# P.V ahead of the transposes of P in TensorE's slots, with the ring of two banks counted in that order

## What was changed

In a slot that holds P.V, TensorE now issues P.V after the projections and ahead of the transposes of P. `ring_order` lists the entry of P.V in front of that of the transposes, so every later entry's bank and wait follow the new order. What the other engines do in a slot, and in which order, is as before. The part behind the loop over the slots (the end of the last block) keeps its order.

```diff
 def ring_order(slots, x_slots):
     order = []
     for slot in range(slots):
+        if slot in PV_SLOTS:
+            order.append(("pv", PV_SLOTS[slot] - (GROUPS if PV_SLOTS[slot] == GROUPS - 1 else 0)))
         order.append(("turn", slot - LAG))
         if slot in x_slots:
             order.append(("x", x_slots[slot]))
-        if slot in PV_SLOTS:
-            order.append(("pv", PV_SLOTS[slot] - (GROUPS if PV_SLOTS[slot] == GROUPS - 1 else 0)))
     return order
...
+                    if blk.pv(u):
+                        late_by = int(PV_SLOTS[u] == GROUPS - 1)
+                        p_v(blk, PV_SLOTS[u], ring(blk, "pv", PV_SLOTS[u] - late_by * GROUPS), late_by)
                     if not (blk.first and u < LAG):
                         turn(blk, u)
                     if u in blk.x_slots():
...
                         x_turn(ring(blk, "x", t), t, blk.x_no(t) + 1)
-                    if blk.pv(u):
-                        late_by = int(PV_SLOTS[u] == GROUPS - 1)
-                        p_v(blk, PV_SLOTS[u], ring(blk, "pv", PV_SLOTS[u] - late_by * GROUPS), late_by)
```

## What the kernel has to compute

```python
def _L0_xattn_ref(q, k, v, mask, Wq, bq, Wk, bk, Wv, bv, Wo, bo):
    qh, kh, vh = heads(q, Wq, bq), heads(k, Wk, bk), heads(v, Wv, bv)
    scores = jnp.einsum('bhqd,bhkd->bhqk', qh, kh) / math.sqrt(DK)
    scores = jnp.where(mask == 0, jnp.float32(-1000000000.0), scores)
    weights = jax.nn.softmax(scores, axis=-1)
    out = jnp.einsum('bhqk,bhkd->bhqd', weights, vh)
    out = out.transpose(0, 2, 1, 3).reshape(b, -1, H * DK)
    return out @ Wo.T + bo

x = x + _L0_xattn_ref(_layernorm(x), ctx_1024, ctx_1024, mask, ...)
x = x + _L0_ffn_ref(_layernorm(x), W1, b1, W2, b2)
```

## The kernel as it stood

| | |
|---|---|
| time, median of 3 | 1039.55 us (1039.24 to 1039.69) |
| the profiled execution's own time | 1039.47 us |
| its span | 1037.7 us |
| TensorE busy | 1016.8 us (98%) |
| VectorE, ScalarE, GpSimd busy | 732.4, 581.3, 651.3 us |
| TensorE busy between 60 and 440 us | 369.12 of 380 us |
| TensorE's share of the chain that ended last | 87% |
| granted TensorE clock | 1.00 |
| weight loads of P.V, idle before them for VectorE's xT_lo | 3.0 us, 5 times |
| P.V's matmuls (L662) | 256, in 30 slots of the loop over slots and twice behind it, eight records each |

### Its profile

How to read it: one execution, slowest core, us unless ns; L and a number is a source line. 1 busy time by engine, 2 the same in 40 slices (tenths; PEclk the granted TensorE clock), 3 DMA queues, 4 the chain that set the end, 5 groups by cost and what they waited for, 6 DMA issues and landing times.

```text
span 1037.7 us, 19015 instructions
## 1 busy us (share of the span) xinstructions
PE 1016.8 (98%) x5796; PEld 815.3 (79%) x5796; DVE 732.4 (71%) x2074; ACT 581.3 (56%) x1617; POOL 651.3 (63%) x582
## 2 busy tenths in 40 slices
PE   8899999999999899999999999999999999999998
PEld 7677777677777578888888888888888888888887
DVE  7778878688788878567686657687756668545554
ACT  4788988889898754444444443364344354434331
POOL 2576565565686859556586667377755658675630
PEclk9999999999999999999999999999999999999999
DMA  9203232222323252211153131126121216221102
GB/s 308 88 22 93 82 94 84 71 85 87 117 89 103 92 173 81 72 52 61 41 187 118 49 103 53 41 89 220 60 77 47 61 42 193 70 63 60 41 21 81
DMA packets 78546, 92.69 MB, mean 89 GB/s; under 512 B 5360, under 2 KB 43760, under 8 KB 78448
## 3 DMA queue, kind: packets, MB, share of 16 engines
q1 hardware_dynamic: 78016, 91.51, 27.6%
q10 hardware_dynamic: 432, 0.01, 0.0%
HBM read 74.72 MB, written 16.78 MB: 88 GB/s over the span
## 4 chain that ended last, share of the span: by engine, by line
PE 87%; DVE 6%; ACT 4%; issue 2%; DMA 0%; SPq 0%; POOL 0%; DVEq 0%; ACTq 0%
PE bank L591 26%; PE bank L593 25%; PE bank L592 25%; PE bank L649 4%; ACT sc L902 3%; PE bank L638 2%; PE bank L617 2%; PE bank L662 2%; DVE sc L1259 2%; DVE xn L1132 1%; DVE oT_hi L1183 1%; ACT pT L895 0%; DVE xT_lo L1144 0%; DVE xT_hi L1137 0%; DMA wq_raw<-in_wqT 0%
## 5 line engine op out<-in xcount | busy, mean ns | idle before, releaser
L1316 DVE TENSOR_TENSOR res<-bank,res 128x512 f32<-128x512 f32 x256 | 175.6, 688 | 155.6 <-PE bank L593 152.1
L1467 POOL TENSOR_TENSOR sc<-sc,row_inv 128x512 f32<-128x512 f32 x128 | 139.8, 1094 | 112.6 <-DVE row_inv L1248 112.2
L987 ACT ACTIVATE part<-bank,b_col 128x512 f32<-128x512 f32 x128 | 88.0, 688 | 203.3 <-PE bank L593 203.1
L902 ACT ACTIVATE sc<-sc,neg_max 128x128 f32<-128x128 f32 x512 | 198.2, 393 | 6.3 <-DVE neg_max L1259 6.3
L591 PE MATMUL bank<-w_hi,h_lo 128*128 128x512 f32 x512 | 199.8, 390 | 0.1
L593 PE MATMUL bank<-w_hi,h_hi 128*128 128x512 f32 x512 | 199.5, 390 | 0.0
L592 PE MATMUL bank<-w_lo,h_hi 128*128 128x512 f32 x512 | 199.3, 389 | 0.0
L591 PE MATMUL bank<-op_hi,a_lo 128*128 128x512 f32 x448 | 177.0, 395 | 0.9 <-ACT part L987 0.9
L593 PE MATMUL bank<-op_hi,a_hi 128*128 128x512 f32 x448 | 174.7, 390 | 0.0
L592 PE MATMUL bank<-op_lo,a_hi 128*128 128x512 f32 x448 | 174.5, 390 | 0.0
L1001 ACT ACTIVATE h_hi<-part 128x512 fp32r<-128x512 f32 x128 | 81.0, 632 | 143.0 <-DVE part L1293 140.3
(11 more groups left out here) (85 smaller groups left out, 1852.4 us busy)
## 6 DMA issues: line engine op xcount, KB each, us to landing
a_raw<-in_w SPq DMA_DIRECT2D x64, 256.0 KB, 3.1
w_raw<-in_w SPq DMA_DIRECT2D x32, 512.0 KB, 3.6
xn<-in_x SPq DMA_DIRECT2D x32, 256.0 KB, 2.7
res<-in_x SPq DMA_DIRECT2D x32, 256.0 KB, 2.7
x_between<-res SPq DMA_DIRECT2D x32, 256.0 KB, 2.0
xn<-x_between SPq DMA_DIRECT2D x32, 256.0 KB, 3.5
res<-x_between SPq DMA_DIRECT2D x32, 256.0 KB, 4.1
out<-res SPq DMA_DIRECT2D x32, 256.0 KB, 2.7
```

What stands on the lines that cost most here:

```text
L902: last = act.activation(sc[:, n, t, :], sc[:, n, t, :], ACT.Exp, bias=neg_max[:, n, t:t + 1], scale=-1.0, accum_out=row_sum[:, n, t:t + 1])
L987: act.activation(part[k][:], UP_BANK[X][:, :], ACT.Relu if k == 3 else ACT.Identity, bias=b1_col[:, m:m + 1]).then_inc(lifted, 1)
L1316: dve.tensor_tensor(res_of(t), ACC_BANK[t % 4][:, :], res_of(t), ALU.add).then_inc(added, 1)
L1467: pool.tensor_tensor(sc[:, n], sc[:, n], row_inv[:, n, :].unsqueeze(2).to_broadcast([P, 4, KEYS]), ALU.mult).then_inc(scaled, 1)
```

## On the chip

The kernel needs nearly the same time, 0.35% more.

The changed kernel took 1043.71 us (median of 9 runs, 1042.15 to 1044.04), the kernel before 1039.69 us beside it (9 runs, 1039.01 to 1041.12): 4.0 us more, ratio 1.0035, 95% interval 1.0026 to 1.0043. The execution profiled took 1043.74 us with a span of 1042.0 us, 4.3 us above the span before.

The account below looks back on a forecast made before the run. The prediction took TensorE's instruction spacing to bound the attention stage: 6.3 us more for the order, about 1 back from x's bank, 1.5 more of new waits, 1 absorbed, giving 1045.3 us, range 1040.5 to 1049.5.

Parts of the forecast that it names:

- TensorE's spacing sets the time in the attention stage: Between 60 and 440 us TensorE is busy 369.1 of 380 us, so how closely its instructions follow each other counts.
- The new order costs 0.21 us a slot, 6.3 us: Last projection matmul to scores in a P.V slot: 1.97 us instead of 1.76; thirty slots change, 6.3 us more.
- the projection ahead of P.V: In a P.V slot, the projection was expected to drain before P.V starts: 0.39 us from last projection matmul to P.V.
- The other two distances: In a P.V slot: P.V to transposes 0.99 us; transposes to scores 0.53, plus 0.06 for transposes that nothing overlaps.
- P.V needs the previous slot's pT (ScalarE's copy of the transposed P) sooner: P.V needs that copy 0.53 us sooner; counted within about 1.5 us of new waits.
- 1 us given back by x's bank: P.V no longer needs x's bank emptied (3.0 us of weight-load idle, partly hidden): about 1 us back.
- 1.5 us of new ones: P.V waiting for the previous slot's pT, next slot's transposes for VectorE to empty P.V's bank: about 1.5 us more.
- 1 us of delay absorbed: Waits on TensorE that exist anyway absorb some of the added delay, about 1 us.
- The rival: Projection overlaps P.V; earlier P.V removes more of 10.9 us idle than it adds: 1036.5 us; faster by over 0.2%: 0.08.

## Afterwards

### Why the prediction was right, and where its terms were off

The main cause of the 4.0 us: P.V works on strips of 32 columns and the scores on strips of 32 rows of TensorE's array. Before, they stood next to each other, so the array changed its form three times in a slot (full to columns, columns to rows, rows to full). With the transposes, which use the full array, put between them, it changes four times, and at such a change the next instruction starts later. The traces show 1.76 us from the last projection matmul to the scores before and 1.92 after, 0.16 us in each of 30 slots, 4.8 us in all, of which waits that were there anyway took up a part. A single matmul added ahead of the transposes in these slots made the kernel 3.1 us slower at the full width of the array and 8.0 us slower on a strip of 32 columns, behind the same waits, so it is the strip that costs. About 1 of the 4.0 us is something else: a lower clock in five of the nine runs.

- **TensorE's spacing sets the time in the attention stage.** Right: with the same matmuls its busy time rose from 1016.8 to 1022.6 us, about 1.6 us of it by the lower clock. With P.V first in three of the four slots and no fall of the clock it rose to 1020.8 us.
- **The new order costs 0.21 us a slot, 6.3 us.** Right in kind, too large: 0.16 and 4.8 us. The step that failed is the projection ahead of P.V. The prediction let it finish its whole 0.39 us first, and P.V starts 0.33 us behind it. The other two distances were taken from pairs of the same instructions elsewhere in the trace of before (P.V to transposes 0.99, transposes to scores 0.53, and 0.06 for transposes that nothing overlaps) and came out at 1.00 and 0.59, as forecast.
- **P.V needs the previous slot's pT (ScalarE's copy of the transposed P) sooner.** Right, in one of the four slots: in slot 7 of seven blocks P.V started 0.43 to 0.48 us behind the projection instead of 0.33, as that copy ended only then, some 1 us in all. In slot 15 the new order cost 0.02 us in four blocks, because before the scores behind it stood waiting for the copy of Q for 0.12 us there.
- **Waits: 1 us given back by x's bank, 1.5 us of new ones, 1 us of delay absorbed, so 0.5 us less.** Each sort of wait came, but with other sizes. P.V's own wait for x's bank, 1.1 us, is gone, as forecast. Waits for VectorE's copy of P.V's output rose by 3.0 us (0.2 to 3.2), 2.0 of them at the loop's back edge, which the prediction didn't look at. The transposes of x waited 2.9 us less for the copy of x (3.6 to 0.7). TensorE's waits fell by 2.0 us in all (12.5 to 10.5). The transposes of x in slot 10 show the absorption: before they waited 0.39 to 0.52 us in each of the six middle blocks, after at most 0.17. VectorE gets there at its own time, so delay that TensorE has gathered in the slots ahead of it costs nothing. With P.V first in slots 3, 7 and 11 only, 1.9 of 3.7 us arrived in the time.
- **The clock was not in the prediction.** In the profiled execution TensorE waited 2.03 us at the loop's back edge, and the granted clock fell from 1.00 to 0.50 behind it, which cost about 1.6 us; five of nine runs show it in their mean clock. These five are 1.5 us above the other four (medians 1043.85 and 1042.36), and this lifts the median.

So the sum of the profiled execution is 4.8 us for the order, 1.6 for the clock and 2.0 back from waits: 4.4 us, where the span grew by 4.3. That it comes out so close is in part luck: gaps that hide below overlapping matmuls, as those of slots 7 and 15, are in none of the three terms. The forecast of 1045.3 us was 1.6 us too high: the order was overstated by 1.5 us and what waits give back was understated by 1.5, and the fallen clock, worth about 1 us at the median (4.0 less the 3.0 by which the four runs without it exceed the 1039.4 us of the runs before without it), hid a part of both; that the forecast came as near as 1.6 us is in this part luck. The rival, that the projection overlaps P.V and the earlier P.V removes more idle time than it adds, for 1036.5 us, didn't come true: the overlap is 0.06 us only (0.33 instead of 0.39), and the 2.0 us by which the waits shrank don't reach 4.8.

The wait at the back edge follows from the ring's new order in slot 15. Slot 15 is the last ahead of the branch back to the loop's start. VectorE stands still for 3.07 us there in both kernels. The Trainium skill, "Runtime: NRT & Kernel Launch", section Instruction fetch mechanics, says that a taken branch to a page outside the present window stalls an engine for a fetch; the trace shows the standstill at this branch, and no run here shows that a fetch is its cause. Before, the transposes of P in slot 0 needed a bank that ScalarE empties; after, they need the one with P.V's output, which VectorE copies only behind its standstill. With P.V first in slot 15 alone this wait was 1.82 us, and with slot 15 left out it was gone, and none of 11 runs had a mean clock under 0.999. Whether the wait is what makes the clock fall stays open in part: six of 25 runs of the kernel before had a clock of 0.998 as well, and the execution with the 1.82 us wait had none. Over all six kernels the fall was more frequent where the profiled wait was longer: in none of 23 runs at 0.79 to 1.09 us, in 6 of 25 at 1.30, in 4 of 11 at 1.82 and in 5 of 9 at 2.03.

### What to carry to other kernels

Count how often the order of TensorE's instructions changes between the full array and strips of rows or columns, and keep strip work next to strip work: here one change more in a slot cost 0.16 us. Most of the price can be read ahead of the change, from start-to-start distances of the same pairs elsewhere in the trace; the pair that stood nowhere in the trace of before, projection and P.V, was the one that was missed. Of time added to the bounding engine expect only a part in the result where other engines set some of its waits (here about half), and look at a loop's back edge when entries of a ring are reordered, since an engine that stands still there holds whatever waits for its first instruction.

### What the runs showed of the hardware that was not expected

- Transposes between P.V and the scores pay on both sides: 0.66 us instead of 0.60 for the four, and 0.59 us until the scores instead of the 0.36 to 0.44 us until full-width work.
- The scores start 1.00 us behind the start of P.V, full-width transposes also 1.00 us: from column strips to row strips costs here what it costs to go to the full array.
- A full-width matmul of 128 columns in fp32 leaves two records and took 0.22 us of the stream ahead of the transposes. Four transposes of the same size leave one record each and together take 0.36 us ahead of a projection.
- The granted clock was 0.50 right behind a wait of 2.03 us, and it stayed at 1.00 behind one of 1.82 us in another kernel's execution.
